# Last stage of an audio tower: the gate is multiplied onto the relu outputs on GpSimd, and TensorE sums the experts in one bank

## The chip, the cores and the metric

One NeuronCore of one Trainium2 chip runs the whole kernel in one launch. The metric is device time in microseconds, from the start to the end of the execution; lower is better.

## What is computed

The reference runs three layers of a state-space scan over 128 sequences (375 steps, halved between the layers to 93), then attention, then a mixture of 16 experts of which each token uses two. The change touches only the expert part of the last stage:

```python
gate_logits = x @ gate_w + gate_b                 # 16 experts
topk_vals, topk_idx = jax.lax.top_k(gate_logits, 2)
topk_w = jax.nn.softmax(topk_vals, axis=-1)
h = jax.nn.relu(jnp.einsum('bsh,ehf->bsef', x, w1) + b1)
expert_out = jnp.einsum('bsef,efh->bseh', h, w2) + b2
moe = sum over the two chosen experts of topk_w * expert_out
y = layernorm(x + moe) * gamma + beta
```

The kernel computes all 16 experts for every token and weighs them with a gate that is zero for 14 of them.

## The kernel before

The state-space layers fill the first 6650 us and are not touched. The last stage, `attention_ffn_stage`, works on 16 groups of 8 sequences. Two sequences lie side by side on the partitions (`b` = 0 and 1, 64 features each), four such pairs in the columns, so that a group is a tile of 128 partitions by N = 372 columns.

Every engine walks the same order, written out in `pipeline`: a group has 16 steps, x = 0 to 15, one for each expert. In step x an engine does its part of `expert(k, par, x)`, then one step of the attention of a later group (`attend`, whose steps 6 to 15 fall in x = 0 to 9, and whose steps 0 to 5 of the group after it fall in x = 10 to 15), then one step of `finish` of the group before. Engines run their queues strictly in this order and meet only at semaphores.

One expert before: TensorE multiplies by w1 into `pH` (`first`, one expert ahead, `pH` is a single buffer of two banks), ScalarE evacuates it with a relu into `hidden`, TensorE multiplies by w2 into `pF` (two buffers, one for even and one for odd experts), VectorE multiplies `pF` by the broadcast gate into `scaled` (L1196), and GpSimd adds `scaled` to `acc` (L1233). The bias of w2 times the gate is a matmul into `pG` in attend step 15 (L985), to which VectorE adds the token itself, giving `base` (L1187), from which `acc` starts.

The gate reaches all partitions by way of DRAM: in attend step 14 VectorE copies the transposed gates to `gates_t`, and in step 15 SyncE stores them and reads them back in four quarters, each broadcast to 64 partitions for each `b` (L900, L906), into `gate_all`. The names below: `pH`, `pF`, `pT`, `pG`, `pE`, `pB` are PSUM; `f_cen`, `f_sq`, `f_stat`, `f_xn` belong to the layernorms; `f_fin_n`, `f_fin_a`, `f_res` to the last one, of `finish`.

Of the kernel before, what the change touches and what calls it, by code (L numbers as in the profile page):

```python
# [739 lines left out]
GP = 4  # L740
# [4 lines left out]
EARLY = 6  # L745
QUARTER = E_FFN // 4


def attention_ffn_stage(nc, io, mem, out):

    with ExitStack() as ctx:
# [41 lines left out]
        gates = sb("f_gates", [LT, SEQS, E_FFN])  # L793
        gate_all = [sb(f"f_gate_all{i}", [128, E_FFN, N]) for i in range(2)]
# [3 lines left out]
        hidden = sb("f_hidden", [128, 2, 2, N])  # L798
        scaled = sb("f_scaled", [128, 2, N])
        base = [sb(f"f_base{i}", [128, N]) for i in range(2)]  # L800
        acc = [sb(f"f_acc{i}", [128, N]) for i in range(2)]
# [11 lines left out]
        with nc.Block() as block:  # L813
            @block.sync
            def _(sp):
                for n, tile in {**w, **rows}.items():
                    src = io[n] if n in w else io[n].partition_broadcast(LT).rearrange("p a c -> p (a c)")
                    sp.dma_start(tile[:], src).then_inc(sem("weights"), 16)
                sp.wait_ge(sem("weights"), 16 * (len(w) + len(rows)))

            @block.vector
            def _(dve):
                nc.vector.memset(eps_c[:], EPS).then_inc(sem("eps"), 1)
                dve.wait_ge(sem("weights"), 16 * (len(w) + len(rows)))
# [56 lines left out]
        with nc.Block() as block:  # L881
            @block.sync
            def _(sp):
# [8 lines left out]
                def attend(k, par, st):  # L892
# [28 lines left out]
            def _(pe):  # L921
# [9 lines left out]
                def attend(k, par, st):  # L931
# [45 lines left out]
                    if st == 14:  # L977
                        pe.wait_ge(sem("gates"), k + 1)
                        for g in range(GP):
                            ins = tr(pT[0:2 * E_FFN, g * LT:(g + 1) * LT],  # L980
                                     gates[:, 2 * g:2 * g + 2, :].rearrange("p b x -> p (b x)"), ident[0:LT, 0:LT])
# [15 lines left out]
                def expert(k, par, x, nxt):  # L997
                    if isinstance(k, int) and k == 0 and x == 0:
                        first(0, 0, 0)
                    to = expert_ahead(k, par, x, nxt, 1)  # L1000
                    if to is not None:
                        first(*to)
                    pe.wait_ge(sem("hidden"), k * E_FFN + (x + 1))
                    if positive(k * E_FFN + (x - 1)):
                        pe.wait_ge(sem("scaled"), k * E_FFN + (x - 1))
                    for b in range(2):
                        ins = mm(pF[x % 2][64 * b:64 * b + 64, 0:N], w["w2_t"][:, x, :], hidden[:, x % 2, b, :],  # L1007
                                 start=True, stop=True)
                    ins.then_inc(sem("expert_ps"), 1)

                def finish(k, par, st):
                    if st == 6:
                        pe.wait_ge(sem("summed"), k * E_FFN + E_FFN)
                        for g in range(GP):
                            ins = tr(pE[0:LT, g * 128:(g + 1) * 128], acc[par][:, g * LT:(g + 1) * LT], ident[:])
# [4 lines left out]
            def _(act):  # L1020
# [27 lines left out]
                def relu(k, par, x):  # L1048
                    act.wait_ge(sem("hidden_ps"), k * E_FFN + (x + 1))
                    if positive(k * E_FFN + (x - 1)):  # L1050
                        act.wait_ge(sem("expert_ps"), k * E_FFN + (x - 1))
                    a(hidden[:, x % 2, :, :], pH[:, :, 0:N], ACT.Relu, bias=w["b1_t"][:, x:x + 1]  # L1052
                      ).then_inc(sem("hidden"), 1)

                def expert(k, par, x, nxt):
                    if isinstance(k, int) and k == 0 and x == 0:
                        relu(0, 0, 0)
                    to = expert_ahead(k, par, x, nxt, 1)
# [9 lines left out]
            def _(dve):  # L1068
# [29 lines left out]
                def attend(k, par, st):  # L1098
# [70 lines left out]
                    if st == 13:  # L1169
# [4 lines left out]
                        v.tensor_tensor(gates[:], code[:], over(top[:, 3, :]), ALU.mult).then_inc(sem("gates"), 1)  # L1174
                    if st == 14:
# [4 lines left out]
                        if positive(k - 1):  # L1180
                            dve.wait_ge(sem("scaled"), k * E_FFN - E_FFN)
                        v.tensor_copy(gates_t[:], pT[0:2 * E_FFN, 0:N]).then_inc(sem("gates_t"), 1)
                    if st == 15:
                        dve.wait_ge(sem("bias2_ps"), k + 1)
                        if positive(k - 1):
                            dve.wait_ge(sem("summed"), k * E_FFN - (2 * E_FFN - 1))
                        v.tensor_tensor(base[par][:], pG[:, 0:N], xn2_t[par][:], ALU.add).then_inc(sem("base"), 1)  # L1187
                        assert made["attend_step"] == ATTEND_STEPS, made

                def expert(k, par, x, _):  # L1190
                    if x % QUARTER == 0:
                        dve.wait_ge(sem(f"gate_in{x // QUARTER}"), k * 32 + 32)
                    dve.wait_ge(sem("expert_ps"), k * E_FFN + (x + 1))
                    if positive(k * E_FFN + (x - 1)):
                        dve.wait_ge(sem("summed"), k * E_FFN + (x - 1))
# [25 lines left out]
                pipeline(dve, attend, expert, finish)  # L1221

            @block.gpsimd
            def _(pool):
                def expert(k, par, x, nxt):
                    if x == 0:
                        pool.wait_ge(sem("base"), k + 1)
                        if positive(k - 1):
                            pool.wait_ge(sem("fin_ps"), k - 1)
                    pool.wait_ge(sem("scaled"), k * E_FFN + (x + 1))  # L1230
                    if positive(k * E_FFN + x):
                        pool.wait_ge(sem("summed"), k * E_FFN + x)
                    nc.gpsimd.tensor_tensor(acc[par][:], base[par][:] if x == 0 else acc[par][:],  # L1233
                                            scaled[:, x % 2, :], ALU.add).then_inc(sem("summed"), 1)
# [82 lines left out]
```

## Time and profile before

| | |
|---|---|
| three runs | 7525.84, 7525.53, 7510.31 us (median 7525.53) |
| profiled execution | 7511.4 us, its span 7509.6 us |
| busy in the span | TensorE 88%, VectorE 87%, ScalarE 59%, GpSimd 40% |
| steady groups of the last stage | 49.0 us each (12 of them in 587.8 us) |
| mean granted TensorE clock, whole span | 0.935 |

A group of the last stage is read from one store of the gates to the next. The shares over the whole span are mostly those of the state-space layers, so they say little of this stage; its own are in the rows below.

### The profile page before, as it was taken

What the parts mean: (1) busy time and instruction counts of PE and PEld (TensorE: products, weight loads), DVE (VectorE), ACT (ScalarE), POOL (GpSimd) and SP (SyncE); (2) the same over time, 40 slices, a digit from 0 to 9 for tenths busy, and PEclk for the clock granted to TensorE, in tenths of its full rate; (3) what the DMA queues carried; (4) which work ended last, traced back from release to release, by engine and by line L of the source; (5) the groups of instructions that cost most, each with busy time, mean ns of one, the idle gap of its engine ahead of it and who ended that gap; (6) DMA issues with size and microseconds to landing.
All of it is one profiled execution on the core that took longest, in us unless ns stands there. A gap on an engine that the chain in (4) does not pass through costs nothing. (4 is left out here: it accounts for less than half of the span.)

```text
span 7509.6 us, 276807 instructions
## 1 busy us (share of the span) xinstructions
PE 6627.2 (88%) x98656; PEld 5508.2 (73%) x98656; DVE 6514.3 (87%) x3872; ACT 4418.1 (59%) x10804; POOL 3030.6 (40%) x5617
## 2 busy tenths in 40 slices
PE   4999999899999999989989999989989999968887
PEld 4788878788887787878877777777778777743333
DVE  5999999899998899989988888888888888867776
ACT  3666666666666666666666666666666666633333
POOL 4434334343433343333444444444444444413333
PEclk9999999999999999999999999999999999978888
DMA  3555555555554555545555455455455545523332
GB/s 93 133 138 130 133 131 134 134 130 136 130 134 129 134 130 134 133 130 136 137 138 139 133 135 136 135 136 137 132 138 143 135 132 135 135 76 78 78 76 59
DMA packets 797899, 943.69 MB, mean 126 GB/s; under 512 B 417643, under 2 KB 709640, under 8 KB 782688
## 3 DMA queue, kind: packets, MB, share of 16 engines
q1 hardware_dynamic: 797152, 931.87, 47.4%
q8 instruction: 695, 11.39, 0.6%
q14 instruction: 52, 0.43, 0.0%
HBM read 753.65 MB, written 440.03 MB: 159 GB/s over the span
## 5 line engine op out<-in xcount | busy, mean ns | idle before, releaser
L613 DVE TENSOR_TENSOR_SCAN hst<-dec,psD 128x1024 f32<-128x1024 f32 x2688 | 5896.0, 2265 | 708.3 <-ACT psD L562 644.3
L445 PE MATMUL psD<-rhs_u,lhs_b 108*128 108x96 bf16 (+1 forms) x26880 | 2886.0, 295 | 552.3 <-DMA rhs_u<-u_parts_mem 243.9
L445 PEld LDWEIGHTS psD<-rhs_u,lhs_b 108*128 108x128 bf16 (+1 forms) x26880 | 2285.3, 135 | 1103.9 <-issue 603.5
L569 ACT ACTIVATE dec<-psA 128x496 f32<-128x496 f32 x5376 | 2880.2, 589 | 40.9 <-PE psA L461 9.5
L461 PE MATMUL psA<-rhs_a,w_a 72*128 72x124 bf16 x21504 | 1827.2, 228 | 1.5 <-ACT dec L569 1.1
L461 PEld LDWEIGHTS psA<-rhs_a,w_a 72*128 72x128 bf16 x21504 | 1566.1, 110 | 4.7 <-ACT dec L569 3.2
L476 PE MATMUL psY<-hst,mix 128*16 128x128 f32 x43008 | 1508.2, 280 | 2.3 <-DVE hst L613 2.3
L562 ACT ACTIVATE psD<-hst 128x32 f32<-128x32 f32 x2304 | 520.4, 226 | 1483.9 <-PE psD L445 1483.5
L476 PEld LDWEIGHTS psY<-hst,mix 128*16 128x16 f32 x43008 | 1091.4, 96 | 176.7 <-issue 16.1
L655 POOL TENSOR_TENSOR mix<-c_pad,side 128x96 f32<-128x96 f32 x896 | 283.9, 355 | 1091.2 <-PE psY L476 1089.1
L694 POOL TENSOR_TENSOR parts_u<-rest_u,ones 93x256 bf16<-93x256 f32 x224 | 161.5, 721 | 1081.4 <-ACT rest_u L544 1081.4
L562 ACT ACTIVATE psD<-zeros 128x32 f32<-128x32 f32 x384 | 76.6, 200 | 752.8 <-PE psD L445 750.1
L1052 ACT ACTIVATE f_hidden<-f_pH,f_b_t 128x744 f32<-128x744 f32 x256 | 225.3, 880 | 473.2 <-PE f_pH L993 473.2
L686 POOL TENSOR_TENSOR delta<-z_exp,z_pos 128x186 f32<-128x186 f32 x224 | 129.7, 579 | 905.8 <-ACT z_exp L529 905.8
L1233 POOL TENSOR_TENSOR f_acc<-f_acc,f_scaled 128x372 f32<-128x372 f32 x240 | 246.6, 1027 | 458.7 <-DVE f_scaled L1196 448.8
L576 ACT ACTIVATE yev<-psY 128x384 f32<-128x384 f32 x448 | 219.7, 490 | 136.6 <-PE psY L476 101.8
L663 POOL TENSOR_TENSOR xp<-xf,ones 128x90 f32<-128x90 f32 x448 | 169.5, 399 | 306.8 <-ACT xf L519 254.4
L993 PE MATMUL f_pH<-f_xn_t,f_w_t 64*128 64x372 f32 x1024 | 260.8, 581 | 22.6 <-ACT f_hidden L1052 22.5
L1007 PE MATMUL f_pF<-f_hidden,f_w_t 128*64 128x372 f32 x1024 | 239.7, 549 | 16.5 <-DVE f_scaled L1196 16.5
L636 POOL TENSOR_TENSOR yx<-yx 93x512 f32<-93x512 f32 x96 | 121.6, 1267 | 267.3 <-DMA yx<-xd_mem 266.9
L1196 DVE TENSOR_TENSOR f_scaled<-f_pF,f_gate_all 128x372 f32<-128x372 f32 x256 | 135.2, 538 | 102.9 <-PE f_pF L1007 96.7
L993 PEld LDWEIGHTS f_pH<-f_xn_t,f_w_t 64*128 64x128 f32 x1024 | 89.0, 204 | 135.1 <-ACT f_hidden L1052 108.5
(150 smaller groups left out, 4899.8 us busy)
## 6 DMA issues: line engine op xcount, KB each, us to landing
lhs_b<-b_parts_mem SPq DMA_DIRECT2D x1344, 135.0 KB
b_parts_mem<-b_parts_mem SPq DMA_DIRECT2D x448, 288.0 KB, 3.5
rhs_a<-d_parts_mem SPq DMA_DIRECT2D x896, 104.6 KB
rhs_u<-u_parts_mem SPq DMA_DIRECT2D x1344, 67.5 KB
b_parts_mem<-parts_b SPq DMA_DIRECT2D x224, 288.0 KB, 4.1
u_parts_mem<-u_parts_mem SPq DMA_DIRECT2D x448, 144.0 KB, 3.7
d_parts_mem<-d_parts_mem SPq DMA_DIRECT2D x448, 139.5 KB, 3.4
y_mem<-yev SPq DMA_DIRECT2D x3136, 6.0 KB
```

The source lines that it names most:

```text
L445: ins = mm(out[:, 1 + q:2 + q + PIECES * (T - 1):PIECES, :], lhs_b[par][0:KROWS * T, c, q, sec, :], rhs_u[par][0:KROWS * T, 0:T, c, q, sec ...
L461: ins = mm(psA[m][:, r * EP * RUN:(r + 1) * EP * RUN], w_a[layer][:, c, :], rhs_a[par][:, :, c, blk * RUN:(blk + 1) * RUN], start=True, st ...
L476: ins = mm(psY[32 * t:32 * t + 16, (blk % 3) * 128:(blk % 3 + 1) * 128], mix[par][:, blk, t, r, :, :].rearrange("p h m -> p (h m)"), state ...
L562: a(dst, src, ACT.Copy).then_inc(s["carry_done"], 1)
L569: a(dec[:, i % 3, m * EB:(m + 1) * EB, 1:SLOTS], psA[m][:, 0:EB * RUN].rearrange("p (e t) -> p e t", t=RUN), ACT.Exp).then_inc(s["exp_done ...
L576: a(yev[:, 3 * half:3 * half + 3, :, :], psY[:, 0:384].rearrange("p (c e h) -> p c h e", c=3, h=2), ACT.Copy).then_inc(s["evac_done"], 1)
L613: nc.vector.tensor_tensor_scan(hst[:, blk % 3, h * EH:(h + 1) * EH, :].rearrange("p e t -> p (e t)"), dec[:, i % 3, :, :].rearrange("p e t ...
L655: p.tensor_tensor(dst, src, on, ALU.mult).then_inc(s["mix_done"], 1)
L993: ins = mm(pH[:, b, 0:N], w["w1_t"][64 * b:64 * b + 64, x, :], xn2_t[par][64 * b:64 * b + 64, :], start=True, stop=True)
L1007: ins = mm(pF[x % 2][64 * b:64 * b + 64, 0:N], w["w2_t"][:, x, :], hidden[:, x % 2, b, :], start=True, stop=True)
L1052: a(hidden[:, x % 2, :, :], pH[:, :, 0:N], ACT.Relu, bias=w["b1_t"][:, x:x + 1]).then_inc(sem("hidden"), 1)
L1233: nc.gpsimd.tensor_tensor(acc[par][:], base[par][:] if x == 0 else acc[par][:], scaled[:, x % 2, :], ALU.add).then_inc(sem("summed"), 1)
```

## The change

The gate moves from behind the second matmul to in front of it. ScalarE still writes relu outputs to `hidden`, now a ring of four, and runs two experts ahead. GpSimd multiplies `hidden` in place by the gate (128 partitions by 744 columns, both `b` at once). TensorE starts the bank `pF[par]` of the group with the bias matmul and adds all 16 experts' w2 products to it. VectorE takes no part in an expert; once in a group, in `finish` step 0, it adds the token to the sum (`fin_t`). `hidden` has the 128 inner features on its partitions and both `b` in its columns, so the gate of either `b` is now wanted on all 128 partitions: the broadcast has twice the bytes, in four DMAs instead of eight. For that the rows of the gates are interleaved as (expert, b), and the tables `b2_t` and `halves_b` are loaded by two DMAs each.

```diff
+RING = 4
-        gate_all = [sb(f"f_gate_all{i}", [128, E_FFN, N]) for i in range(2)]
+        gate_all = [sb(f"f_gate_all{i}", [128, E_FFN, 2, N]) for i in range(2)]
-        hidden = sb("f_hidden", [128, 2, 2, N])
+        hidden = sb("f_hidden", [128, RING, 2, N])
+        fin_t = sb("f_fin_t", [128, N])
...
                         for q in range(4):
                             part = slice(QUARTER * q, QUARTER * (q + 1))
-                            for b in range(2):
-                                src = mem["gates"][par][E_FFN * b + QUARTER * q:E_FFN * b + QUARTER * (q + 1), :]
-                                sp.dma_start(
-                                    gate_all[par][64 * b:64 * b + 64, part, :].rearrange("p x n -> p (x n)"),
-                                    src.rearrange("x n -> (x n)").unsqueeze(0).to_broadcast([64, N * QUARTER])
-                                ).then_inc(sem(f"gate_in{q}"), 16)
+                            src = mem["gates"][par].rearrange("(x b) n -> x b n", b=2)[part].rearrange(
+                                "x b n -> (x b n)").unsqueeze(0).to_broadcast([128, 2 * N * QUARTER])
+                            sp.dma_start(gate_all[par][:, part, :, :].rearrange("p x b n -> p (x b n)"),
+                                         src).then_inc(sem(f"gate_in{q}"), 16)
...
-                    if st == 15:
-                        pe.wait_ge(sem("gates_t"), k + 1)
-                        mm(pG[:, 0:N], w["b2_t"][:], gates_t[:], start=True, stop=True).then_inc(sem("bias2_ps"), 1)
...
-                    to = expert_ahead(k, par, x, nxt, 1)
+                    to = expert_ahead(k, par, x, nxt, 2)
                     if to is not None:
                         first(*to)
-                    pe.wait_ge(sem("hidden"), k * E_FFN + (x + 1))
-                    if positive(k * E_FFN + (x - 1)):
-                        pe.wait_ge(sem("scaled"), k * E_FFN + (x - 1))
+                    if x == 0:
+                        pe.wait_ge(sem("gates_t"), k + 1)
+                        if positive(k - 1):
+                            pe.wait_ge(sem("fin_t"), k - 1)
+                        mm(pF[par][:, 0:N], w["b2_t"][:], gates_t[:], start=True, stop=False,
+                           skip_group_check=True).then_inc(sem("bias2_ps"), 1)
+                    pe.wait_ge(sem("gated"), k * E_FFN + (x + 1))
                     for b in range(2):
-                        ins = mm(pF[x % 2][64 * b:64 * b + 64, 0:N], w["w2_t"][:, x, :], hidden[:, x % 2, b, :],
-                                 start=True, stop=True)
+                        ins = mm(pF[par][64 * b:64 * b + 64, 0:N], w["w2_t"][:, x, :], hidden[:, x % RING, b, :],
+                                 start=False, stop=x == E_FFN - 1, skip_group_check=True)
...
-                    v.tensor_tensor(scaled[:, x % 2, :], pF[x % 2][:, 0:N], gate_all[par][:, x, :],
-                                    ALU.mult).then_inc(sem("scaled"), 1)
                 def finish(k, par, st):
                     if st == 0:
                         made["finish_step"] = 0
+                        dve.wait_ge(sem("expert_ps"), k * E_FFN + E_FFN)
+                        v.tensor_tensor(fin_t[:], pF[par][:, 0:N], xn2_t[par][:], ALU.add).then_inc(sem("fin_t"), 1)
...
-                    nc.gpsimd.tensor_tensor(acc[par][:], base[par][:] if x == 0 else acc[par][:],
-                                            scaled[:, x % 2, :], ALU.add).then_inc(sem("summed"), 1)
+                    if x % QUARTER == 0:
+                        pool.wait_ge(sem(f"gate_in{x // QUARTER}"), k * 16 + 16)
+                    pool.wait_ge(sem("hidden"), k * E_FFN + (x + 1))
+                    nc.gpsimd.tensor_tensor(hidden[:, x % RING, :, :], hidden[:, x % RING, :, :],
+                                            gate_all[par][:, x, :, :], ALU.mult).then_inc(sem("gated"), 1)
```

VectorE's queue before, in x = 11 to 14 of a group of the loop; `f_xn` is what TensorE waits for in x = 13, `f_xn_t` what it waits for in x = 14:

```order
L1196 TENSOR_TENSOR f_scaled<-f_pF,f_gate_all 128x372
L1193 REGISTER_ALU
L1196 TENSOR_TENSOR f_scaled<-f_pF,f_gate_all 128x372
L1090 REGISTER_ALU
L1091 TENSOR_TENSOR f_xn<-f_cen,f_stat 93x2x4x64
L1208 TENSOR_TENSOR f_fin_n<-f_fin_c,f_fin_s 93x512
L1077 REGISTER_ALU
L1210 TENSOR_TENSOR f_fin_a<-f_fin_n,f_gamma_r 93x512
```

The same place in the changed kernel, from the row that ends the sums of `f_xn` to the end of `finish`:

```order
L1091 TENSOR_REDUCE f_stat<-f_sq 93x8
L1095 REGISTER_ALU
L1096 TENSOR_TENSOR f_xn<-f_cen,f_stat 93x2x4x64
L1204 TENSOR_TENSOR f_fin_n<-f_fin_c,f_fin_s 93x512
L1082 REGISTER_ALU
L1206 TENSOR_TENSOR f_fin_a<-f_fin_n,f_gamma_r 93x512
L1082 REGISTER_ALU
L1208 TENSOR_TENSOR f_fin_a<-f_fin_a,f_beta_r 93x512
L1082 REGISTER_ALU
L1212 REGISTER_ALU
L1213 TENSOR_TENSOR f_res<-f_fin_a,f_hid_1 93x4x2x64
L1119 COPY f_xn_t<-f_pB 128x372
```

The multiplies by the gate between the rows are gone; the order of the rest is the same, and all of it from `f_xn` to `f_res` stands, as before, ahead of the copy `f_xn_t`.

TensorE's queue before, around the transposes of the gates in x = 8 and the bias matmul in x = 9 (`f_b_t` is the table of w2's biases):

```order
L980 MATMUL f_pT<-f_ident,f_gates 32x93 x4
L993 MATMUL f_pH<-f_xn_t,f_w_t 128x372 x2
L1007 MATMUL f_pF<-f_hidden,f_w_t 64x372 x2
L985 MATMUL f_pG<-f_gates_t,f_b_t 128x372
L993 MATMUL f_pH<-f_xn_t,f_w_t 128x372 x2
```

And the changed kernel's where the next group begins, x = 0 and 1:

```order
L992 MATMUL f_pH<-f_xn_t,f_w_t 128x372 x2
L1004 REGISTER_ALU
L1006 REGISTER_ALU
L1007 MATMUL f_pF<-f_gates_t,f_b_t 128x372
L1009 REGISTER_ALU
L1011 MATMUL f_pF<-f_hidden,f_w_t 64x372 x2
```

The bias matmul has moved from x = 9 of one group to x = 0 of the next, ahead of its first w2 product.

## Rows read from the trace of the kernel before

**Rows 1.** Three groups in stretches: busy us of each engine, granted clock, DMA share.

```profile
core 0: us, PE busy (x) PEld busy (x) DVE busy (x) ACT busy (x) POOL busy (x), PEclk, DMA share, GB/s
6907.86:6956.41 48.55, 40.46 (x208) 16.35 (x206) 36.91 (x72) 16.74 (x25) 16.66 (x17) 0.89 0.34 76
6956.41:7006.78 50.37, 41.40 (x208) 17.65 (x208) 36.91 (x72) 16.79 (x25) 16.23 (x17) 0.87 0.32 73
```

**Rows 2.** Timeline of the gates' store: the first and the last of 13 steady ones.

```profile
6809.45 0.33 SPq L900 DMA_DIRECT2D gates_mem<-f_gates_t  x1
...
7397.29 0.33 SPq L900 DMA_DIRECT2D gates_mem<-f_gates_t  x1
```

**Rows 3.** Waits of TensorE, then one of VectorE, over 12 groups: total, times, longest.

```profile
PE f_pT L980 <- DVE f_gates L1174: 32.3, 12, 2.7
PE f_pT L939 <- DVE f_xn_t L1114: 19.3, 12, 2.5
...
DVE f_scaled L1196 <- PE f_pF L1007: 60.6, 49, 2.5
```

**Rows 4.** Groups of instructions by line, same 12 groups: busy us, mean ns.

```profile
L1233 POOL TENSOR_TENSOR f_acc<-f_acc,f_scaled 128x372 f32<-128x372 f32 x180 | 185.5, 1031 | 361.4 <-DVE f_scaled L1196 353.8
L1196 DVE TENSOR_TENSOR f_scaled<-f_pF,f_gate_all 128x372 f32<-128x372 f32 x192 | 101.2, 537 | 63.6 <-PE f_pF L1007 58.4 <-DVE f_code L1168 2.3 <-DVE f_den L1138 2.3
```

**Rows 5.** Timeline, x = 12 to 14 of one group, VectorE, ScalarE and GpSimd.

```profile
6967.28 0.30 ACT L1026 ACTIVATE f_stat<-f_stat,f_eps 93x8 f32<-93x8 f32 x1 [1.88 <-DVE f_stat L1086]
...
6967.78 2.35 POOL L1233 TENSOR_TENSOR f_acc<-f_acc,f_scaled 128x372 f32<-128x372 f32 x2 [2.57 <-DVE f_scaled L1196]
...
6968.07 1.23 DVE L1091 TENSOR_TENSOR f_xn<-f_cen,f_stat 93x512 f32<-93x512 f32 x1
6969.23 1.46 DVE L1208 TENSOR_TENSOR f_fin_n<-f_fin_c,f_fin_s 93x512 f32<-93x512 f32 x1
```

**Rows 6.** Single lines over the stage: shortest, median, longest ns.

```profile
L1091 DVE TENSOR_TENSOR f_xn<-f_cen,f_stat x31: 687/1228/1236, 6711.4 to 7435.4; 93x512 f32<-93x512 f32 x31
L1085 DVE SCALAR_TENSOR_TENSOR f_sq<-f_cen x31: 686/686/689, 6709.4 to 7433.2; 93x512 f32<-93x512 f32 x31
```

**Rows 7.** GpSimd's two-input products and sums of other widths: shortest, median, longest ns.

```profile
L686 POOL TENSOR_TENSOR delta<-z_exp,z_pos x49: 576/579/587, 5013.7 to 6466.6; 128x186 f32<-128x186 f32 x49
L1233 POOL TENSOR_TENSOR f_acc<-f_acc,f_scaled x240: 965/970/1360, 6743.3 to 7495.8; 128x372 f32<-128x372 f32 x120
L636 POOL TENSOR_TENSOR yx<-yx x50: 1256/1262/1306, 5002.8 to 6486.7; 93x512 f32<-93x512 f32 x50
```

**Rows 8.** Timeline of two experts that nothing else delays, TensorE and ScalarE.

```profile
6941.20 0.90 PE L993 MATMUL f_pH<-f_xn_t,f_w_t 64*128 64x372 f32 x4 [0.20 <-ACT f_hidden L1052]
6942.02 0.85 PE L1007 MATMUL f_pF<-f_hidden,f_w_t 128*64 128x372 f32 x4
6942.14 0.88 ACT L1052 ACTIVATE f_hidden<-f_pH,f_b_t 128x744 f32<-128x744 f32 x1 [1.00 <-PE f_pH L993]
6943.07 0.90 PE L993 MATMUL f_pH<-f_xn_t,f_w_t 64*128 64x372 f32 x4 [0.20 <-ACT f_hidden L1052]
```

**Rows 9.** Timeline, TensorE at the gates, the q/k products, and half clock after a wait.

```profile
6925.92 0.89 PE L939 MATMUL f_pT<-f_xn_t,f_wq_t 128*128 128x372 f32 x2 [2.39 <-DVE f_xn_t L1114]
6955.40 0.74 PE L980 MATMUL f_pT<-f_ident,f_gates 93*32 93x93 f32 x4 [2.69 <-DVE f_gates L1174]
6956.06 1.61 PE L993 MATMUL f_pH<-f_xn_t,f_w_t 64*128 64x372 f32 x4
```

**Rows 10.** Timeline, VectorE in x = 0 to 2: the scores' last piece, the wait, the copies.

```profile
6932.78 0.54 DVE L1129 TENSOR_TENSOR f_prob<-f_pG,f_peak 93x372 f32<-93x372 f32 x1
6933.46 0.55 DVE L1196 TENSOR_TENSOR f_scaled<-f_pF,f_gate_all 128x372 f32<-128x372 f32 x1
...
6936.36 0.54 DVE L1135 COPY f_prob_t<-f_pB 93x372 f32<-93x372 f32 x1 [1.33 <-PE f_pT L957]
```

**Rows 11.** The broadcast: its issues, size and time to landing, and the DMA engines meanwhile.

```profile
6909.92 4.95 SPq L906 DMA_DIRECT2D f_gate_all<-gates_mem  x8
f_gate_all<-gates_mem SPq DMA_DIRECT2D x128, 372.0 KB, 8.2
DMA to landing us min/median/max: 3.9/8.0/12.3
6910.93:6914.34 3.41, 3.41 (x10) 0.80 (x8) 2.27 (x5) 0.82 (x1) 0.97 (x1) 0.50 0.97 227
6921.17:6924.58 3.41, 2.36 (x14) 0.86 (x12) 3.31 (x5) 1.28 (x2) 0.99 (x1) 1.00 1.02 221
```

More of the change, by code:

```diff
@@ L792, in attention_ffn_stage @@
         top = sb("f_top", [LT, 6, SEQS])
-        gates = sb("f_gates", [LT, SEQS, E_FFN])
-        gate_all = [sb(f"f_gate_all{i}", [128, E_FFN, N]) for i in range(2)]
+        gates = sb("f_gates", [LT, GP, E_FFN, 2])
+        gate_all = [sb(f"f_gate_all{i}", [128, E_FFN, 2, N]) for i in range(2)]
         fin_n = sb("f_fin_n", [LT, SEQS, D])
@@ L816, in _ @@
                 for n, tile in {**w, **rows}.items():
+                    if n in ("b2_t", "halves_b"):
+                        for b in range(2):
+                            sp.dma_start(tile[b:2 * E_FFN:2, :],
+                                         io[n][E_FFN * b:E_FFN * (b + 1), :]).then_inc(sem("weights"), 16)
+                        continue
                     src = io[n] if n in w else io[n].partition_broadcast(LT).rearrange("p a c -> p (a c)")
                     sp.dma_start(tile[:], src).then_inc(sem("weights"), 16)
-                sp.wait_ge(sem("weights"), 16 * (len(w) + len(rows)))
+                sp.wait_ge(sem("weights"), 16 * (len(w) + len(rows) + 2))
             @block.vector
@@ L823, in _ @@
                 nc.vector.memset(eps_c[:], EPS).then_inc(sem("eps"), 1)
-                dve.wait_ge(sem("weights"), 16 * (len(w) + len(rows)))
+                dve.wait_ge(sem("weights"), 16 * (len(w) + len(rows) + 2))
                 for n in ("wq_t", "wk_t", "wv_t"):
@@ L1012, in finish @@
                     if st == 6:
[L1013 removed]
+                        pe.wait_ge(sem("fin_t"), k + 1)
                         for g in range(GP):
[L1015 removed]
+                            ins = tr(pE[0:LT, g * 128:(g + 1) * 128], fin_t[:, g * LT:(g + 1) * LT], ident[:])
                         ins.then_inc(sem("fin_ps"), 1)
@@ L1049, in relu @@
                     act.wait_ge(sem("hidden_ps"), k * E_FFN + (x + 1))
-                    if positive(k * E_FFN + (x - 1)):
-                        act.wait_ge(sem("expert_ps"), k * E_FFN + (x - 1))
-                    a(hidden[:, x % 2, :, :], pH[:, :, 0:N], ACT.Relu, bias=w["b1_t"][:, x:x + 1]
+                    if positive(k * E_FFN + (x + 1 - RING)):
+                        act.wait_ge(sem("expert_ps"), k * E_FFN + (x + 1 - RING))
+                    a(hidden[:, x % RING, :, :], pH[:, :, 0:N], ACT.Relu, bias=w["b1_t"][:, x:x + 1]
                       ).then_inc(sem("hidden"), 1)
@@ L1057, in expert @@
                         relu(0, 0, 0)
-                    to = expert_ahead(k, par, x, nxt, 1)
+                        relu(0, 0, 1)
+                    to = expert_ahead(k, par, x, nxt, 2)
                     if to is not None:
@@ L1173, in attend @@
                         then(v.reciprocal(top[:, 3, :], top[:, 2, :]))
-                        v.tensor_tensor(gates[:], code[:], over(top[:, 3, :]), ALU.mult).then_inc(sem("gates"), 1)
+                        v.tensor_tensor(gates[:].rearrange("p g x b -> p g b x"),
+                                        code[:].rearrange("p (g b) x -> p g b x", b=2),
+                                        wide(top[:, 3, :].rearrange("p (g b) -> p g b", b=2), E_FFN),
+                                        ALU.mult).then_inc(sem("gates"), 1)
                     if st == 14:
@@ L1180, in attend @@
                         if positive(k - 1):
-                            dve.wait_ge(sem("scaled"), k * E_FFN - E_FFN)
+                            dve.wait_ge(sem("gated"), k * E_FFN - E_FFN)
                         v.tensor_copy(gates_t[:], pT[0:2 * E_FFN, 0:N]).then_inc(sem("gates_t"), 1)
[L1183 to L1187, printed above, removed]
-                        assert made["attend_step"] == ATTEND_STEPS, made
[L1190 to L1195, printed above, removed]
-                    v.tensor_tensor(scaled[:, x % 2, :], pF[x % 2][:, 0:N], gate_all[par][:, x, :],
-                                    ALU.mult).then_inc(sem("scaled"), 1)
+                        assert made["attend_step"] == ATTEND_STEPS, made
                 def finish(k, par, st):
@@ L1220, in finish @@
                         assert made["finish_step"] == FINISH_STEPS, made
-                pipeline(dve, attend, expert, finish)
+                pipeline(dve, attend, nothing, finish)
             @block.gpsimd
```

13 lines of the change are left out of this document (2 added, 11 removed).

## The prediction

> **What bounds the kernel now.** I began with the stretches of two groups of the last stage [rows 1] and the stores of the gates, which mark its period [rows 2]: (7397.29 − 6809.45) / 12 = 49.0 us. The reader should see that no engine is full. TensorE is busy 41 us, part of it at half clock (0.87 to 0.89 granted), VectorE 36.9, ScalarE and GpSimd under 17. So the period is a chain that passes between engines. The waits [rows 3] say between which: TensorE stands 32.3/12 = 2.7 us a group for the gates and 19.3/12 = 1.6 for the copy `f_xn_t`, both VectorE's, and VectorE stands 60.6/12 = 5.0 us for `pF`, which it wants only for the product with the gate. The attention of one group follows that of the other on VectorE, in order, so I take VectorE's queue as the spine of the period: its own work plus the answers that it waits for, 36.9 + 12.1 = 49.0.
>
> Where nothing else delays them, experts follow each other at 6943.07 − 6941.20 = 1.87 us [rows 8]: 0.9 us of w1 product and 0.88 us of relu in turn, since `pH` is single. The w2 product lies under the relu. The change leaves this loop as it is.
>
> **What goes.** VectorE loses 16 products at 0.54 us = 8.6 us a group [rows 4], and the 5.0 us of waits for `pF` [rows 3]. `base` becomes `fin_t`, one sum of the same size for another: zero. The bias matmul moves from x = 9 to x = 0; about 0.8 us of TensorE in either place.
>
> **What GpSimd now takes.** A sum of 372 columns took 970 ns, one of 186 columns 579 ns: 2.1 ns a column. From 970 up, 744 columns make 970 + 372 × 2.1 = 1.75 us; from the 512-column row, 1.26 + 232 × 2.1 = 1.75 [rows 7]. The upper bound is twice 970, 1.94. I take 1.76, and with 0.07 between two of them 1.83 us an expert, 29 us a group. That is under 49, and just under the 1.87 us of the expert loop. By throughput GpSimd is hidden, with 1.94 it would add 0.14 us to each undisturbed expert, some 1 us a group.
>
> **What it does to VectorE.** This is the term that decides. `f_xn` takes 1.23 us while GpSimd works [rows 5], where its shortest is 0.687 [rows 6]; right behind it `f_fin_n`, of the same size, takes 1.46, and GpSimd's two sums take 2.35 where two alone are 1.94. The ends fit a lock: `f_xn` (started 6968.07, ended 6969.30) is its own 0.69 counted from 6968.61, 0.14 before GpSimd's first sum, begun 6967.78, ends at 6968.75. `f_fin_n` then waits for the second sum in the same way. Both read two operands from SBUF, as GpSimd's instruction does; reductions and operations with one operand in PSUM show no such stretching. So each time VectorE reaches a two-SBUF operation while GpSimd works, it waits for the end, and GpSimd waits for VectorE the other way round. Before, that cost VectorE 0.54 + 0.77 + 0.12, about 1.4 us a group.
>
> The Trainium skill, page SBUF — State Buffer, section "SBUF: two separate sides", says that VectorE and GpSimd share one port pair as an exclusive lock, held for a whole instruction, by whichever of a VectorE operation with two SBUF inputs and a GpSimd operation starts first. By it the squares and centrings (SCALAR_TENSOR_TENSOR) wait too, and the sum is the +5.5 us a group worked out below. The rows of this case bear the lock out for TENSOR_TENSOR (1.23 us for 0.69).
>
> For SCALAR_TENSOR_TENSOR the rows are silent: `f_sq` took 686 to 689 ns in all 31 cases [rows 6], but none of those I looked at ran beside GpSimd. I price it by the nearest row, `f_xn`, which has the same size and the same kinds of operands; that it is exempt is the second rival.
>
> After the change GpSimd's instruction is 1.76 us instead of 0.97 and is there 29 of 49 us instead of 16. VectorE has 24 two-SBUF operations a group: 8 of layernorms and residuals in the attention, 11 in the gates, 5 in the finish. I laid one group out from the durations above: relu x is done 1.90 us after its w1 product starts, GpSimd's product begins 0.06 later, VectorE's operations follow each other at 0.72 (512 columns) or 0.32 us (128). The meetings, with VectorE's wait in us: `f_hid` in x = 10, 0.9; `f_cen`, 1.3; `f_xn`, 1.55; two of the four operations of the finish in x = 12, 1.5 each; in x = 2, `f_cen` 1.35 and `f_sq` 1.5; in the gates' chain of x = 6 to 8, where experts 8 to 10 come by, 0.45, 1.6 and 1.6. Together 13.2. The bounds: at most 16 meetings of 1.6, 26 us; at least none.
>
> **The sum for a group.** VectorE's own work is 36.9 − 8.6 − 1.4 = 26.9. The answers it waits for are 12.1 before, of which 5.0 were for `pF`; but the products with the gate also filled waits that open now, as between the scores and the probabilities: the last piece ends at 6933.32 and the copy starts at 6936.36, 3.0 us, of which the profile counts 1.33 as idle [rows 10]. In the layout they come to: q/k products 2.0, scores 1.9, probabilities 3.0, attention 0.9, two rstd 1.2, transposes 0.8, logits 1.8, gates' transpose 0.7, in all 12.3. So 26.9 + 12.3 + 13.2 = 52.4 at full clock. The waits of TensorE grow, from 2.7 at the gates to about 5, from 1.6 to 2.4 at `f_xn_t` [rows 9] to about 4, and new ones of 1 to 3 at `f_xn` and `f_xn2`. After the 2.69 us wait for the gates the w1 product took 1.61 instead of 0.90: the granted clock had fallen to 1.2 GHz [rows 9]. More and longer waits mean more of it; answers of about 7 us of TensorE's work on the spine at half clock for a third of the time add 2 us, bounds 0 and 7. That makes 54.5, against 49.0: +5.5 us. The break-even is a VectorE wait of 13.2 − 5.5 = 7.7 us.
>
> Fourteen groups pay it: of 16, the last has no attention beside it, and the first and the last but one pay about half. 14 × 5.5 = +77 us. Two more small DMAs at 0.45 us in the tables' load and 1 us saved behind the last expert cancel. On the profiled 7511.4 this is 7588; since two of three runs were at 7525, I say 7595.
>
> **The broadcast.** 372 KB × 8 = 3.05 MB become 6.1 MB. Before, the DMA engines were full (share 1.0) at 221 to 227 GB/s from 6910.9 to some 6924 [rows 11]; the double will take 27 us. If quarters land in their order, the first takes 1.53 MB / 227 GB/s = 6.7 us and the 2.3 us that the quickest landing of before (3.9 us, of which 1.6 for 372 KB) spent otherwise: 9 us after its issue at 6909.9, so 11.5 us after the transposes of the gates at 6907.5. GpSimd wants it with the first relu of the next group, 15.4 us after them, and the later ones 13 us or more apart, against 6.7 us for each to land. Hidden, with nearly 4 us to spare. Outputs and features queue behind it on SyncE with more than 30 us to spare.
>
> **The rivals.**
> - *Faster.* GpSimd's products fall mostly beside VectorE's reductions and PSUM reads, since both start from the same events, and the meetings cost under 7.7 us. With 4 us the spine is 45.3, and TensorE, 36 us of work at full clock and some half clock, does not stop it: −3.7 × 14 = −52, 7465 to 7475. For it: 13.6 us of VectorE's time is really taken off a queue that is the spine. Against it: the median `f_xn` waited [rows 6], with a third of GpSimd's time. Chance 0.22.
> - *About nothing.* Only TENSOR_TENSOR is held up, SCALAR_TENSOR_TENSOR not: three meetings, 4.2 us, go, and the sum is +1.3 or less, with full clock −0.7: 7500 to 7540. Chance 0.14, of which half is within 0.2%.
> - *Broadcast late.* If all four DMAs share the engines evenly, the first quarter lands with the last, 29 us after the gates instead of 15.4, and each of 15 groups waits up to 13.6 us: 7710. Against it: the 372 KB transfers landed at a median 8.2 us though all eight took 14 [rows 11], which is in order. Chance 0.05.
> - *The forecast*, lock waits of 10 to 18 us a group: 7550 to 7670. Chance 0.59.
>
> **How the numbers follow.** The forecast's case gives 7595. Below it lie the two cheaper cases with 0.36; the low end at 7475 takes in most of them, the high end at 7680 the half clock at its bound, and leaves out the late broadcast. A measurement of this kernel tells about 0.2% (15 us) from no change. Faster: 0.22 + 0.04 = 0.26; same 0.09; slower 0.65.
>
> **What the profile after would show.** Right: the gates' stores 53 to 57 us apart; VectorE's `f_cen`, `f_sq`, `f_xn` and gates' rows with longest durations up to 2.3 us where they were 0.69; GpSimd's product at 1.76 us alone and up to 2.4 beside VectorE; TensorE's wait for the gates near 5 us; granted clock below 0.87. Wrong, and faster: these rows near their shortest, and a period under 49. A late broadcast would show as GpSimd waiting for `gate_in` at x = 0. If SCALAR_TENSOR_TENSOR is exempt, its rows stay at 0.686 beside a running GpSimd. What would most upset the forecast is that a wait of VectorE makes TensorE late, and so GpSimd idle, at the next meeting: the 13.2 us are laid out for one phase of a cycle that settles where it likes.

## The result and the profile after

The changed kernel took 7610.9 us (median of four runs, 7606.6 to 7624.2) against 7518.0 for the kernel before on the same chips (four runs, 7510.3 to 7525.8): a ratio of 1.0127, 95% interval 1.0107 to 1.0146. It is 1.3% slower, and inside the range 7475 to 7680.

The profiled execution took 7624.2 us, its span 7622.4 against 7509.6 before: 112.8 us more. The head of the page, busy us of each engine:

```profile
span 7622.4 us, 275562 instructions
PE 6660.1 (87%) x98656; PEld 5524.5 (72%) x98656; DVE 6542.8 (86%) x3616; ACT 4417.5 (58%) x10804; POOL 3241.7 (43%) x5617
```

These totals show little of the stage: VectorE is busy 28 us more, although it lost 256 instructions. The stores of the gates give the period, as in [rows 2]:

```profile
6823.37 0.33 SPq L904 DMA_DIRECT2D gates_mem<-f_gates_t  x1
...
7507.40 0.34 SPq L904 DMA_DIRECT2D gates_mem<-f_gates_t  x1
```

That is 684.0 / 12 = 57.0 us a group, 8.0 more than before. The same stretch in busy time, clock and DMA, the counterpart of [rows 1] over 12 groups:

```profile
6823.37:7507.40 684.03, 513.88 (x2476) 220.45 (x2472) 472.89 (x661) 201.40 (x300) 355.45 (x192) 0.84 0.32 118
```

VectorE has 661 instructions where it had 852, and is busy 472.9 us (39.4 a group) where it was 36.9 in the two groups of [rows 1]. Its single lines say why; the counterparts of [rows 6], and GpSimd's product (shortest, median, longest ns):

```profile
L1090 DVE SCALAR_TENSOR_TENSOR f_sq<-f_cen x31: 686/2132/2210, 6710.9 to 7544.9; 93x512 f32<-93x512 f32 x31
L1096 DVE TENSOR_TENSOR f_xn<-f_cen,f_stat x31: 686/687/1934, 6712.9 to 7548.3; 93x512 f32<-93x512 f32 x31
L1206 DVE TENSOR_TENSOR f_fin_a<-f_fin_n,f_gamma_r x16: 686/2132/2140, 6834.8 to 7614.0; 93x512 f32<-93x512 f32 x16
L1225 POOL TENSOR_TENSOR f_hidden<-f_hidden,f_gate_all x256: 1748/1763/2257, 6737.3 to 7605.1; 128x744 f32<-128x744 f32 x128
```

The squares of the layernorm, 0.686 us long whenever nothing is in their way, take 2.13 at the median. The timeline of x = 10 to 12 shows the alternation:

```profile
6943.40 3.93 POOL L1225 TENSOR_TENSOR f_hidden<-f_hidden,f_gate_all 128x744 f32<-128x744 f32 x2 [0.42 <-ACT f_hidden L1056]
...
6944.27 1.44 DVE L1089 SCALAR_TENSOR_TENSOR f_cen<-f_stat,f_hid 93x512 f32<-93x512 f32 x1
...
6945.75 2.13 DVE L1090 SCALAR_TENSOR_TENSOR f_sq<-f_cen 93x512 f32<-93x512 f32 x1
...
6947.91 0.68 DVE L1091 TENSOR_REDUCE f_stat<-f_sq 93x8 f32<-93x512 f32 x1
6948.63 0.30 ACT L1030 ACTIVATE f_stat<-f_stat,f_eps 93x8 f32<-93x8 f32 x1 [3.43 <-DVE f_stat L1091]
```

The reader should see a queue of two: with 1.76 us for one product, GpSimd's first ends at about 6945.2 and lets `f_cen` through, the second waits for `f_cen`, `f_sq` waits for the second, and ScalarE stands 3.4 us for the sum of the squares, with the next relu behind it. Without that relu GpSimd has nothing to multiply, so `f_xn`, next in VectorE's queue, meets no product and takes its own 0.69 us:

```profile
6949.20 0.69 DVE L1096 TENSOR_TENSOR f_xn<-f_cen,f_stat 93x512 f32<-93x512 f32 x1 [0.61 <-ACT f_stat L1032]
6950.06 2.05 POOL L1225 TENSOR_TENSOR f_hidden<-f_hidden,f_gate_all 128x744 f32<-128x744 f32 x1 [2.73 <-ACT f_hidden L1056]
```

TensorE's waits over the same 12 groups, the counterpart of [rows 3]:

```profile
PE f_pB L929 <- DVE f_xn L1096: 61.0, 24, 3.6
PE f_pT L941 <- DVE f_xn_t L1119: 46.0, 12, 4.1
PE f_pT L982 <- DVE f_gates L1179: 39.8, 12, 4.7
```

They are 12.2 us a group, all for VectorE. None in this list is for GpSimd: the product is out of TensorE's way and in VectorE's.

### The profile page after: what moved, and what is told of

Its sections match the earlier page's. It is cut to its first block and busy times, and to the rows that moved or that the text cites. A ratio compares the mean times of both kernels' runs of the same rounds, so it can differ in the third digit from the quotient of the medians.

```text
span 7622.4 us, 275562 instructions
## 1 busy us (share of the span) xinstructions
PE 6660.1 (87%) x98656; PEld 5524.5 (72%) x98656; DVE 6542.8 (86%) x3616; ACT 4417.5 (58%) x10804; POOL 3241.7 (43%) x5617
## 5 line engine op out<-in xcount | busy, mean ns | idle before, releaser
L1225 POOL TENSOR_TENSOR f_hidden<-f_hidden,f_gate_all 128x744 f32<-128x744 f32 x256 | 472.8, 1849 | 532.6 <-ACT f_hidden L1056 527.9
L405 PE MATMUL psM<-xf,w_z 128*128 128x186 f32 x448 | 119.8, 349 | 74.1 <-DMA xf<-in_x_dram 73.6
## 6 DMA issues: line engine op xcount, KB each, us to landing
f_gate_all<-gates_mem SPq DMA_DIRECT2D x64, 1488.0 KB, 12.1
```

Source lines behind the costliest of these rows:

```text
L1225: nc.gpsimd.tensor_tensor(hidden[:, x % RING, :, :], hidden[:, x % RING, :, :], gate_all[par][:, x, :, :], ALU.mult).then_inc(sem("gated"), 1)
```

## The experiments

Each kernel ran with the kernel before on the same chip, whose median was 7508 to 7518 us from chip to chip; so kernels that ran on different chips are compared by their ratios. The state-space part ahead of the stage moves a run by some 18 us either way (the first store of the gates lay between 6705 and 6742 us in the profiles), so beside each ratio I give the period of a group, from the stores, and VectorE's busy time in the same 12 groups, both of one profiled execution. "No product", "fill" and "half" leave the gate out wholly or in part, "half the broadcast" uses wrong gates for half of the sequences.

| kernel | us | ratio (95%) | period | VectorE busy a group |
|---|---|---|---|---|
| before | 7508.3 to 7518.0 | 1 | 49.0 | 36.9 |
| changed | 7610.9 | 1.0127 (1.0107–1.0146) | 57.0 | 39.4 |
| no product on GpSimd | 7388.8 | 0.9843 (0.9818–0.9868) | 41.2 | 27.2 |
| a fill in its place | 7405.4 | 0.9856 (0.9839–0.9872) | 41.1 | 27.2 |
| half the product | 7493.6 | 0.9986 (0.9973–0.9999) | 47.8 | 31.1 |
| product in two | 7537.6 | 1.0043 (1.0028–1.0057) | 51.2 | 34.7 |
| product in four | 7511.9 | 0.9997 (0.9986–1.0009) | 48.0 | 31.5 |
| half the broadcast | 7621.1 | 1.0145 (1.0121–1.0169) | 57.0 | 39.4 |
| before, wider sum | 7606.0 | 1.0117 (1.0097–1.0138) | 54.7 | 42.0 |
| before, late finish | 7502.7 | 0.9977 (0.9965–0.9989) | 48.2 | 36.1 |
| two, late finish | 7523.5 | 1.0007 (0.9996–1.0017) | 48.8 | 33.3 |
| four, late finish | 7506.2 | 0.9988 (0.9979–0.9997) | 47.6 | 31.0 |
| two, late, squares on ScalarE | 7552.2 | 1.0049 (1.0032–1.0065) | 51.2 | 31.3 |
| before, late, squares on ScalarE | 7580.2 | 1.0090 (1.0070–1.0111) | 53.1 | 33.1 |

**The product left out.** The copy `f_gates_t`, which waited for `gated` of the group before, waits for its last w2 product in its place (not shown), and the waits for the broadcast go with the product.

```diff
-                    pe.wait_ge(sem("gated"), k * E_FFN + (x + 1))
+                    pe.wait_ge(sem("hidden"), k * E_FFN + (x + 1))
...
-                    pool.wait_ge(sem("hidden"), k * E_FFN + (x + 1))
-                    nc.gpsimd.tensor_tensor(hidden[:, x % RING, :, :], hidden[:, x % RING, :, :],
-                                            gate_all[par][:, x, :, :], ALU.mult).then_inc(sem("gated"), 1)
```

> The changed kernel without GpSimd's product with the gate (left out; the experts are summed ungated): TensorE waits for the relu instead. Lock theory: VectorE's 13 us of waits a group go, its busy time falls from 40.2 to 27 us a group, the period from 57.9 to 43 to 46 us, the run to 7430 to 7470 us. Rival, that the sum in one bank with the bias ahead of it, the doubled broadcast or the longer lead of the relu makes it slow: all of these are still in, so it stays at 7590 or more.

Measured 7388.8 us, lower than the 7430 to 7470 that I had expected. The sum in one bank, the doubled transfer and the relu two ahead are all in this kernel, so none of them makes the change slow; that TensorE must not wait for the end of a broadcast is left to the fill below, where GpSimd still waits for it. Over 12 groups:

```profile
6802.25:7296.34 494.09, 429.32 (x2476) 183.62 (x2474) 325.94 (x661) 201.00 (x300) 0.00 (x0) 0.99 0.44 163
```

VectorE's 661 instructions take 325.9 us here and 472.9 in the changed kernel: the difference, 147 / 12 = 12.2 us a group, is what the waits cost it. The granted clock is 0.99 against 0.84: TensorE now keeps 2.4 GHz.

**As long an instruction that reads almost nothing.** `tiny` and `scratch` are rings of four.

```diff
-                    nc.gpsimd.tensor_tensor(hidden[:, x % RING, :, :], hidden[:, x % RING, :, :],
-                                            gate_all[par][:, x, :, :], ALU.mult).then_inc(sem("gated"), 1)
+                    nc.gpsimd.tensor_tensor(tiny[:, x % RING:x % RING + 1], w["ident"][:, 0:1], w["ident"][:, 1:2], ALU.mult)
+                    nc.gpsimd.memset(scratch[:, x % RING, :], 0.0).then_inc(sem("gated"), 1)
```

> The changed kernel with GpSimd's product replaced (so the sum stays ungated) by a product of one column, which carries the waits, and a fill of 1840 columns of a scratch tile, about 1.7 us together: GpSimd is held as long per expert and TensorE waits for its end as before, but hardly anything is read from SBUF. If any long GpSimd instruction holds VectorE's two-operand operations up: 7580 to 7625 us. If it is its reading of SBUF: as without the product, 7385 to 7430 us. Rival, that the time from relu to w2 product matters: 7600 us in either case.

Measured 7405.4 us with a period of 41.1, as without the product. Lines over the stage, then the 12 groups:

```profile
L1228 POOL MEMSET f_scratch<- x256: 1622/1632/1633, 6740.1 to 7385.4; 128x1840 f32 x128
L1092 DVE SCALAR_TENSOR_TENSOR f_sq<-f_cen x31: 686/687/690, 6713.6 to 7332.6; 93x512 f32<-93x512 f32 x31
6811.52:7304.51 492.99, 427.80 (x2478) 183.01 (x2474) 325.94 (x661) 201.03 (x300) 353.55 (x384) 1.00 0.44 164
```

GpSimd is busy 353.6 us, as long as in the changed kernel (355.5), and TensorE waits for its end as there. VectorE's time is that of an idle GpSimd, 325.9. So it is neither GpSimd's time between relu and w2 product nor its writing to SBUF that costs. What the product does and the fill does not is to read two long operands and to compute with them; I take the reading as the cause, and no run has a GpSimd instruction that reads one operand or computes without reading.

**Half of the product**: only the columns of b = 0, `hidden[:, x % RING, 0, :]`, are multiplied.

> The changed kernel with GpSimd's product over the first 372 of 744 columns only (b = 1 stays ungated, which is left out): 0.97 us instead of 1.76. Lock theory: each meeting costs VectorE at most 0.8 us instead of 1.6 and there are fewer, 13 us become 4 to 6 a group, the run 7490 to 7530 us. Rival, GpSimd's product is in TensorE's way only by its length between relu and w2 product: TensorE hardly waits for it in the profile, so halving it moves nothing, 7600 to 7620 us.

Measured 7493.6 us, within the 7490 to 7530 of the lock. VectorE waits (373.2 − 325.9) / 12 = 3.9 us a group instead of 12.2. That it is not the shorter way from relu to w2 product that helps is shown by the fill, where this way is as long as in the changed kernel.

**The same product in two, and in four.**

```diff
+                    for b in range(2):
+                        ins = nc.gpsimd.tensor_tensor(hidden[:, x % RING, b, :], hidden[:, x % RING, b, :],
+                                                      gate_all[par][:, x, b, :], ALU.mult)
+                    ins.then_inc(sem("gated"), 1)
```

> The changed kernel with GpSimd's product as two instructions of 372 columns, the full result. GpSimd works more, about 2.0 us an expert instead of 1.76. Lock theory: VectorE gets in between the halves, a meeting costs at most 0.85 us, though more operations meet one; its waits fall from 13 to 7 to 10 us a group and the run to 7540 to 7590 us. Rival, GpSimd's total time counts: 0.25 us more on each expert, 7610 to 7660 us.

> The changed kernel with GpSimd's product in four instructions of 186 columns, the full result: about 2.5 us an expert with the gaps instead of 1.76, 40 us a group. Lock theory alone: a meeting costs 0.5 us at most, so below the two-part split, 7490 to 7530 us, unless GpSimd's own time, above the 1.87 us of the loop of relu and w1 product, begins to bound. In that case TensorE waits for GpSimd's product in the profile and the run is 7540 to 7620 us.

Measured 7537.6 us in two, just under the 7540 to 7590 expected, and 7511.9 in four, within 7490 to 7530. The work is the same and GpSimd's busy time goes up, from 355 over 423 to 483 us in 12 groups, while the kernel becomes faster: in two it is 0.4% slower than the kernel before, in four level with it. VectorE's waits are (415.9 − 325.9) / 12 = 7.5 us a group in two and (377.9 − 325.9) / 12 = 4.3 in four. In two:

```profile
L1226 POOL TENSOR_TENSOR f_hidden<-f_hidden,f_gate_all x512: 957/973/1484, 6720.0 to 7507.7; 128x372 f32<-128x372 f32 x171
L1090 DVE SCALAR_TENSOR_TENSOR f_sq<-f_cen x30: 689/1342/1416, 6707.5 to 7446.8; 93x512 f32<-93x512 f32 x30
```

The squares now wait 0.65 us instead of 1.45, beside an instruction of 0.97 instead of 1.76 us: the price of a meeting follows the length of one instruction of GpSimd. In four, a new wait comes up, from 6850 to 7350 us:

```profile
PE f_pT L982 <- DVE f_gates L1179: 45.2, 11, 4.3
PE f_pF L1011 <- POOL f_hidden L1228: 37.5, 42, 1.8
```

TensorE stands 37.5 us in 500 for GpSimd, which has become slow enough to be in the way. A finer cut was not tried; GpSimd's busy time has gone up with each cut.

**Half of the broadcast.** The gates of b = 0 are broadcast and used for both (wrong gates for the other sequences).

```diff
-        gate_all = [sb(f"f_gate_all{i}", [128, E_FFN, 2, N]) for i in range(2)]
+        gate_all = [sb(f"f_gate_all{i}", [128, E_FFN, N]) for i in range(2)]
...
-                                            gate_all[par][:, x, :, :], ALU.mult).then_inc(sem("gated"), 1)
+                                            gate_all[par][:, x, :].unsqueeze(1).to_broadcast([128, 2, N]), ALU.mult).then_inc(sem("gated"), 1)
```

> The changed kernel with the broadcast of the gates for b = 0 alone, used for both b (so the other sequences get a wrong gate): 3.05 MB a group instead of 6.1. Lock theory: the broadcast is hidden, no change, 7600 to 7625 us. Rival, the doubled traffic costs: some tens of us come back, below 7580 us.

Measured 7621.1 us, a period of 57.0 as in the changed kernel. The doubled transfer costs nothing that these runs can tell.

**The wait alone, put into the kernel before.** `scaled`, `base` and `acc` get a second half of zeros, and GpSimd sums all 744 columns.

```diff
-                                            scaled[:, x % 2, :], ALU.add).then_inc(sem("summed"), 1)
+                                            scaled[:, x % 2, :, :], ALU.add).then_inc(sem("summed"), 1)
```

> The kernel before with GpSimd's sum over 744 columns instead of 372 (the second half adds zeros, the result is the full one): 1.76 us instead of 0.97, everything else as before. Lock theory: VectorE waits 5 to 9 us a group instead of 1.4, 7560 to 7620 us. Rival, GpSimd stands behind everything and is 40% busy: no change, 7500 to 7520 us.

Measured 7606.0 us, 1.2% slower: this one edit, on an engine that was 40% busy and behind everything, costs 5.7 us a group (54.7 against 49.0). VectorE's busy time rises by (504.0 − 442.3) / 12 = 5.1 us a group, `f_xn` from a median of 1228 ns to 2009, and no wait of VectorE for the longer sum came up in the profile, so the 5.1 us are in the length of its instructions:

```profile
L1093 DVE TENSOR_TENSOR f_xn<-f_cen,f_stat x31: 687/2009/2017, 6717.6 to 7522.8; 93x512 f32<-93x512 f32 x31
6950.08 3.92 POOL L1235 TENSOR_TENSOR f_acc<-f_acc,f_scaled 128x744 f32<-128x744 f32 x2 [2.51 <-DVE f_scaled L1198]
6950.37 2.01 DVE L1093 TENSOR_TENSOR f_xn<-f_cen,f_stat 93x512 f32<-93x512 f32 x1
6952.31 2.24 DVE L1210 TENSOR_TENSOR f_fin_n<-f_fin_c,f_fin_s 93x512 f32<-93x512 f32 x1
```

**The finish later.** The four last operations of the finish stand ahead of `f_xn_t` in VectorE's queue and meet GpSimd there; they go behind it, and the store of the results moves with them (not shown).

```diff
-                    if st == 12:
+                    if st == 14:
                         dve.wait_ge(sem("rstd3"), k + 1)
```

> The kernel before with the four last operations of the finish moved from x = 12 to x = 14, the full result. VectorE-queue theory: TensorE's 1.6 us wait for f_xn_t goes, some of it returns before the scores: 7470 to 7495 us. Rival, the work is only moved along the same queue: 7500 to 7515 us.

> The full result: GpSimd's product in two instructions (7538 us alone), and besides the four last VectorE operations of the finish moved from x = 12 to x = 14, behind the copy f_xn_t and the q, k, v sums (and the store on SyncE with them). VectorE-queue theory: f_xn_t comes 4 to 6 us earlier, about 2 us of it is lost again before the scores' reductions, so 7480 to 7510 us. Rival, TensorE's work or the loop of relu and w1 product bounds now: 7525 to 7545 us.

> The full result: GpSimd's product in four instructions of 186 columns (7512 us, 47.99 us a group alone) and the last four operations of the finish in x = 14. If the two gains add as they did with the product in two (51.2 to 48.8 us a group): 46 to 47 us a group, 7480 to 7500 us, below both kernels. If GpSimd's own 40 us a group bound by now (TensorE waited 37.5 us for it in 500): 47.5 to 48 us a group, 7500 to 7515 us.

On the kernel before it gives 7502.7 us, ratio 0.9977, a smaller gain than the 7470 to 7495 expected. TensorE's wait of 1.6 us a group for `f_xn_t` is gone, but its waits for the relu grew from 14.6 / 12 = 1.2 to 24.3 / 12 = 2.0 us, and 0.8 is won (49.0 to 48.2). On the product in two the period falls from 51.2 to 48.8, level with the kernel before (49.0), and so is the run: 7523.5, a miss, between the 7480 to 7510 that I had expected and the 7525 of the rival. In four it gives 7506.2 us, ratio 0.9988: the two gains do not add, and it is the second case of the expectation, in which GpSimd's own time begins to bound (TensorE still waits 19.6 / 12 = 1.6 us a group for its product). The two fastest full results are the kernel before with the finish later and the product in four with it, 0.23% and 0.12% under the kernel before; their intervals overlap, and by the period the second is the shorter (47.6 against 48.2), so which is faster stays open. By the ratios both are some 1.4 to 1.5% under the changed kernel.

**The squares on ScalarE.** The three squares a group, two-operand operations of VectorE, become a Square of one operand on ScalarE.

```diff
-                    then(v.scalar_tensor_tensor(sq[:], centred[:], 1.0 / D, centred[:], ALU.mult, ALU.mult))
+                    dve.wait_ge(sem("squares" + which), k + 1)
...
+                def squares(k, which, src, name, at):
+                    act.wait_ge(sem(name), at)
+                    a(sq[:], src[:], ACT.Square, scale=float(D) ** -0.5).then_inc(sem("squares" + which), 1)
```

> The full result: the product split in two, the finish's last four operations in x = 14, and the squares of the three layernorms (two-operand operations of VectorE, three a group) done by ScalarE as a Square of one operand. VectorE-queue and lock theory: three operations of 1.3 us mean go from VectorE, which waits instead about 0.9 us for ScalarE each; 1 to 2 us a group, 7480 to 7510 us. Rival, ScalarE stands behind its relus and makes VectorE wait as long as before: 7515 to 7540 us.

> The kernel before with the finish's last four operations in x = 14 and the squares on ScalarE, the full result. Its squares take 0.69 us and meet no GpSimd instruction, so nothing of a wait is to be won: VectorE waits 0.9 us for ScalarE in the place of 0.72 of its own. Lock theory: same as the late finish alone or slightly slower, 7495 to 7515 us. Rival, VectorE's own time counts: 2.1 us a group, 7470 us.

Both misses: 7552.2 us where 7480 to 7510 was expected, 7580.2 where 7495 to 7515 was, and both outside their rivals too. VectorE is busy less than with the late finish alone (31.3 and 33.1 us against 33.3 and 36.1), yet the period grows. I had weighed only how long VectorE waits for ScalarE, not what stands behind the Square in ScalarE's queue. In the product-in-two kernel:

```profile
7023.40 0.69 DVE L1099 SCALAR_TENSOR_TENSOR f_cen<-f_stat,f_hid 93x512 f32<-93x512 f32 x1
...
7024.12 0.63 ACT L1036 ACTIVATE f_sq<-f_cen 93x512 f32<-93x512 f32 x1 [4.30 <-DVE f_cen L1099]
7024.66 0.86 ACT L1064 ACTIVATE f_hidden<-f_pH,f_b_t 128x744 f32<-128x744 f32 x1
...
7025.57 0.90 PE L992 MATMUL f_pH<-f_xn_t,f_w_t 64*128 64x372 f32 x4 [2.83 <-ACT f_hidden L1064]
```

ScalarE stands 4.30 us for `f_cen`, the relu behind it is late, and TensorE waits 2.83 us for the relu. Over 12 groups TensorE's waits for the relu are 74.6 / 12 = 6.2 us a group here against 30.6 / 12 = 2.6 with the late finish alone; with the same two edits in the kernel before they are 63.4 / 12 = 5.3 against 2.0.

## Why the prediction was right

The sum gave +77 us; the medians moved by 93, the spans of the two profiled executions by 113.

**The deciding term was right in mechanism and total.** It was that VectorE's two-SBUF operations wait for GpSimd's product, 13.2 us a group; measured 12.2. The wide sum in the kernel before shows that such waits alone make a kernel slow, the fill that they do not come from an instruction that reads next to nothing, and the cuts that their price follows the length of the instruction.

**Its parts were right only in places, and the total owes something to luck.** What each group of instructions took beyond its time in the kernel without the product, per group of the stage: `f_hid` 1.0 us (0.9 forecast), the finish's multiply and add 2.8 (3.0), the two `f_cen` 2.2 (2.65), the gates' chain 2.5 (3.65). But `f_xn`, put at 1.55, waited 0.1, and the squares, put at 1.5, waited 3.5: 2.9 for the two `f_sq` of the attention, 0.6 for that of the finish. The wait that the layout gave to `f_xn` fell on the square ahead of it, and errors of 1 to 2 us cancelled.

```profile
L1090 DVE SCALAR_TENSOR_TENSOR f_sq<-f_cen 93x512 f32<-93x512 f32 x24 | 51.2, 2132 | 0.8
L1089 DVE SCALAR_TENSOR_TENSOR f_cen<-f_stat,f_hid 93x512 f32<-93x512 f32 x24 | 42.7, 1777 | 0.8
L1096 DVE TENSOR_TENSOR f_xn<-f_cen,f_stat 93x512 f32<-93x512 f32 x24 | 17.6, 733 | 14.6 <-ACT f_stat L1032 14.6
```

**VectorE's own work**, put at 36.9 − 8.6 − 1.4 = 26.9 us, is 325.9 / 12 = 27.2 without the product. The 1.4 counted one `f_xn` a group; there are two, 1.21 us each at the mean, so the waits of before were 2.0. That the result is near all the same comes from the products with the gate, whose records of 0.54 us overlap their neighbours': 36.9 − 27.2 − 2.0 leaves 7.7 us for them, not 8.6. Without GpSimd's product, and so without a gate, the removal gave 41.2 us a group and 1.6% on the run.

**GpSimd's product**, put at 1.76 us between 1.75 and 1.94, took 1.763 at the median.

**The mis-sized terms** are the answers that VectorE waits for, 12.3 us at full clock, and the 2 us of half clock. VectorE is idle (684.0 − 472.9) / 12 = 17.6 us a group. The kernel without the product, at a clock of 0.99, has (494.1 − 325.9) / 12 = 14.0. Of these the profile counts 152.6 / 12 = 12.7 as waits for answers, near the 12.3; the other 1.3 us are short gaps between its instructions, which the layout left out. What is left, 3.6 us where I had 2, came up where the clock is 0.84: VectorE waits longer for the q and k sums (1.2 us a group), the logits (1.5), the scores (0.6) and the values (0.5). The k products are behind TensorE's wait for `f_xn_t`, in the changed kernel and in the one without the product:

```profile
L942 PE MATMUL f_pG<-f_xn_t,f_wk_t x24: 807/827/827, 6841.7 to 7469.8; 128*128 128x372 f32 x24
L942 PE MATMUL f_pG<-f_xn_t,f_wk_t x24: 476/476/476, 6815.3 to 7267.6; 128*128 128x372 f32 x24
```

That fits the half clock, but that the clock makes all of the 3.6 us is not shown: no run changes it alone. Together 27.2 + 12.2 + 17.6 = 57.0, where I had 54.5. Times 14 the 8.0 us more are 112 us, the difference of the spans; the timed medians moved by 93, since the profiled execution was 13 us above the median of the changed kernel, and that of the kernel before 7 us below its own.

**SCALAR_TENSOR_TENSOR** is held up like TENSOR_TENSOR: 2132 ns at the median for 686. The rule of the Trainium skill's page SBUF — State Buffer, section "SBUF: two separate sides", two SBUF inputs against a GpSimd operation that reads SBUF, is borne out on both sides, by these squares and by the fill (687 ns). The second rival is out, and so is the first, which needed waits under 7.7 us. The late broadcast is out as well: in the 12 groups GpSimd waited for no `gate_in`, and half of the transfer gave the same time.

**The broadcast** was hidden, as forecast, but not for the rate I gave: see below.

**Of the signs in the profile**, the period came out at 57.0, the upper end of 53 to 57; the clock was 0.84, below 0.87; the squares took up to 2.21 us and GpSimd's product up to 2.26; the waits for the gates were 39.8 / 12 = 3.3 us, not near 5; those for `f_xn_t` 3.8 (about 4 forecast); those for `f_xn` and `f_xn2` 5.1 together, within 1 to 3 each. `f_xn` itself, expected among the long rows, mostly kept its shortest time.

## What to carry to other kernels

In this kernel an operation moved to GpSimd cost more than it relieved VectorE of, because VectorE's queue is the spine and full of operations with two SBUF operands: 7.7 us of products and 2.0 us of waits for GpSimd went from its busy time, 12.2 us of such waits came, and its idle time, without the 5.0 us for `pF`, still rose from 12.1 to 17.6 us. Look in the trace for VectorE operations longer than their shortest of the same shape beside a GpSimd instruction, and price the new one by its length times the meetings; cutting GpSimd's instruction helped here until GpSimd itself was waited for. An engine that is "free" by its busy time may still hold up another: GpSimd by what it reads while VectorE wants to, ScalarE by what is queued behind a wait.

## What the runs showed of the hardware beyond that

GpSimd's fill of 1840 columns, 1.63 us, held no operation of VectorE up, though it writes to SBUF: VectorE's busy time over 12 groups was 325.9 us with it and without. A TENSOR_SCALAR from SBUF to SBUF, with one operand, was held up when it met a product, which I had not expected of an operation with a single operand. Of its 16 instances one did, and took 1.76 us where the median is 0.22:

```profile
6766.72 3.62 POOL L1225 TENSOR_TENSOR f_hidden<-f_hidden,f_gate_all 128x744 f32<-128x744 f32 x2 [1.11 <-ACT f_hidden L1056]
6766.73 1.90 DVE L1169 TENSOR_TENSOR f_pick<-f_code,f_top 93x128 f32<-93x128 f32 x1
6768.66 1.76 DVE L1171 TENSOR_SCALAR f_code<-f_pick 93x128 f32<-93x128 f32 x1
```

The broadcast to all 128 partitions moved faster than that to 64 had. Stretches of the changed kernel right after its issue:

```profile
6941.00:6944.00 3.00, 2.79 (x16) 0.80 (x12) 2.97 (x3) 1.42 (x4) 2.36 (x2) 0.94 1.04 341
6953.00:6956.00 3.00, 0.00 (x0) 0.00 (x0) 2.87 (x3) 0.00 (x0) 1.26 (x1) 0.50 1.03 440
```

At about the same full share of the DMA engines it ran at 341 to 440 GB/s, against 221 to 227 in [rows 11]; the last of the 6.1 MB landed some 17 us after its issue, not the 27 forecast. Two things changed together, the length of a row of the transfer, which doubled, and the partitions that one transfer reaches, 128 instead of 64. The kernel with half of the broadcast has the short rows of before and 128 partitions, and it too is fast:

```profile
6941.00:6944.00 3.00, 2.79 (x16) 0.80 (x12) 2.93 (x4) 1.59 (x4) 2.25 (x2) 0.93 1.00 323
6947.00:6949.00 2.00, 0.04 (x2) 0.00 (x0) 1.72 (x2) 0.21 (x1) 0.49 (x1) 1.00 0.96 399
```

It ran at 323 to 399 GB/s in these stretches, and each of its transfers had landed 9.3 us after its issue at the latest, where the same bytes in the same short rows took up to 12.3 us in the kernel before [rows 11]. So most of the gain goes with the 128 partitions (or with four transfers in the place of eight, which changed with them), not with the longer rows.
